# Router logits from the uncentred h1, and an early, split gathering of expert 0's tokens in a fused attention and mixture-of-experts kernel

### What is the reference?

```python
h = h + _L0_attn_ref(_layernorm(h, axis=-1), ...)        # h1
h = h + _L0_ffn_ref(_layernorm(h, axis=-1), Wr, W1, W2)

def _L0_ffn_ref(x, Wr, W1, W2):
    xf = x.reshape(t, d)                                   # t = 8*177, d = 256
    probs = softmax(xf @ Wr)                               # Wr: 256 x 8
    eidx = argmax(probs); p_tok = probs[eidx]
    rank = (tokens before this one with the same eidx)
    keep = rank < cap                                      # cap = 177
    dispatch[eidx, rank] = arange(t)
    xe = xf[dispatch]                                      # 8 x 177 x 256
    ye = relu(xe @ W1[e]) @ W2[e]                          # W1: 256 x 1024, W2: 1024 x 256
    y[dispatch] += ye * p_tok * valid
```

### Which lines change?

The router's weights are centred once on the chip (their mean over the 256 inputs is subtracted), so that the logits can be taken from h1 as it is; the reciprocal deviation comes in as the scale of the exponential alone. h1 is turned by TensorE directly, and the normalised copy is made for batches 6 and 7 only. The first 192 rows of the table (expert 0) are read when batches 0 to 5 are in it, into `far`, and batch 6 is written after that read. The tokens of batches 6 and 7 that belong to expert 0 are added by products of their normalised rows with one-hot tiles of their slots (`hot`), accumulated in PSUM onto the turned `far` rows. `outputs(0)` now stands ahead of `turn_inputs(1)` and `hidden(1)`, expert 1's rows are read first of the eight, and the whole table is read as before for the rest. The constants grow by two blocks (`avg`, `iota`), 305 columns.

```diff
--- before.py
+++ after.py
...
...
-                  ("first", E), ("far", 2), ("tok", 2), ("lneps", 1), ("zero", 1), ("one", 1), ("headmean", P)):
+                  ("first", E), ("far", 2), ("tok", 2), ("lneps", 1), ("zero", 1), ("one", 1), ("headmean", P), ("avg", P), ("iota", CAP)):
...
+        far = flat(Dx[:, :, :])[0:TS, 0:2 * COLS].rearrange("r (t c) -> r t c", t=2)
+        hot = flat(qsg[:, :, :])[0:R, 0:NEAR * 2 * CAP].rearrange("r (n t c) -> r n t c", n=NEAR, t=2)
...
-            for b in range(B):
+            for b in range(B - 1):
                 store_h1(b)
+            for par in range(2):
+                sp.wait_ge(sem["table_io"][par], 16 * (B - NEAR))
+            sp.wait_ge(sem["eDx"], B)
+            sp.dma_start(far, table[0:SLOTS].rearrange("(t r) d -> r t d", t=2)).then_inc(sem["far_in"], 16)
+            store_h1(B - 1)
 
             for par in range(2):
                 sp.wait_ge(sem["table_io"][par], 16 * B)
-            for e in range(E):
+            for e in (1, 0, *range(2, E)):
...
-            def turn_xf(b):
-                pe.wait_ge(sem["xf"], b + 1)
-                turn(ps[:, F2, :], xf, sem["xfT_ps"])
+            def turn_h1(b):
+                pe.wait_ge(sem["h1"], b + 1)
+                turn(ps[:, F2, :], rows[:, b % 2], sem["hT_ps"])
+
+            def router_mean():
+                pe.wait_ge(sem["wts_back"], 48)
+                for k in range(KD):
+                    x = mm(ps[:, C, 0:E], const("avg", P), wrs[:, k, :], k == 0, k == KD - 1)
+                x.then_inc(sem["wr_mean"], 1)
 
             def logits(b):
-                pe.wait_ge(sem["xfT"], b + 1)
+                pe.wait_ge(sem["hT"], b + 1)
                 for t in range(2):
                     for k in range(KD):
-                        x = mm(lgs[:, t * E:(t + 1) * E], xfT[:, k, t * R:(t + 1) * R], wrs[:, k, :],
+                        x = mm(lgs[:, t * E:(t + 1) * E], hT[:, k, t * R:(t + 1) * R], wrs[:, k, :],
                                k == 0, k == KD - 1)
                 x.then_inc(sem["lg_ps"], 1)
...
             turn_embeddings()
-            for i in range(B + 3):
+            step(0)
+            router_mean()
+            for i in range(1, B + 3):
...
+
+            def far_inputs():
+                pe.wait_ge(sem["xe_rows"], 1)
+                for t, (at, n) in enumerate(HALVES):
+                    for k in range(KD):
+                        mm(psB[:, 0, k * CAP + at:k * CAP + at + n], xe[0:n, 0, t, k * P:(k + 1) * P],
+                           cst[0:n, ident_at:ident_at + n], t == 0 and k == 0, False)
+
+            def near_inputs(b):
+                pe.wait_ge(sem["near_oh"], b + NEAR - B + 1)
+                pe.wait_ge(sem["near_xf"], b + NEAR - B + 1)
+                for t, n in enumerate((R, N - R)):
+                    for k in range(KD):
+                        x = mm(psB[:, 0, k * CAP:(k + 1) * CAP], xn2[0:n, b + NEAR - B, t, k * P:(k + 1) * P],
+                               hot[0:n, b + NEAR - B, t, :], False, b == B - 1 and t == 1 and k == KD - 1)
+                if b == B - 1:
+                    x.then_inc(sem["xeT_ps"], 1)
...
-            turn_inputs(0)
+            far_inputs()
+            near_inputs(B - 2)
+            near_inputs(B - 1)
             hidden(0)
-            for e in range(E):
-                if e > 0:
-                    turn_outputs(e - 1)
+            outputs(0)
+            turn_inputs(1)
+            hidden(1)
+            for e in range(1, E):
+                turn_outputs(e - 1)
                 if e + 1 < E:
                     turn_inputs(e + 1)
...
-            def layernorm2(b):
+            def near_rows(b):
                 act.wait_ge(sem["nmr"], b + 1)
                 for t in range(2):
-                    x = nc.scalar.activation(xf[:, t, :], rows[:, b % 2, t, 0:D], ACT.Identity,
+                    x = nc.scalar.activation(xn2[:, b + NEAR - B, t, :], rows[:, b % 2, t, 0:D], ACT.Identity,
                                              bias=rows[:, b % 2, t, C_NMR:C_NMR + 1],
                                              scale=rows[:, b % 2, t, C_RSTD:C_RSTD + 1])
-                x.then_inc(sem["xf"], 1)
-
-            def keep_xfT(b):
-                keep(b, flat(xfT[:, :, :]), ps[:, F2, 0:4 * R], sem["xfT_ps"], sem["xfT"])
+                x.then_inc(sem["near_xf"], 1)
+
+            def keep_hT(b):
+                keep(b, flat(hT[:, :, :]), ps[:, F2, 0:4 * R], sem["hT_ps"], sem["hT"])
 
             def logit_exps(b):
                 act.wait_ge(sem["ldm"], b + 1)
-                fn(rt[:, 1, :], rt[:, 0, :], ACT.Exp, sem["lexp"])
+                act.wait_ge(sem["rstd2"], b + 1)
+                for t in range(2):
+                    x = nc.scalar.activation(rt[:, 1, t * E:(t + 1) * E], rt[:, 0, t * E:(t + 1) * E], ACT.Exp,
+                                             scale=rows[:, b % 2, t, C_RSTD:C_RSTD + 1])
+                x.then_inc(sem["lexp"], 1)
...
                 if route:
                     rstd2(c)
-                    layernorm2(c)
                 if front:
                     keep_S(i)
                 if route:
-                    keep_xfT(c)
+                    keep_hT(c)
+                if route and c >= B - NEAR:
+                    near_rows(c)
...
@@ -860,6 +904,22 @@
                 tt(acc[:, 0, :], acc[:, 1, :], oh[:, 1, :], ALU.add, sem["acc2"])
                 dve.wait_ge(sem["slotsum"], b + 1)
                 tt(slot[:, b % 2, :], rsm[:, 3, :], const("far"), ALU.add, sem["slot"])
+                if b >= B - NEAR:
+                    for t in range(2):
+                        x = nc.vector.tensor_scalar(hot[:, b + NEAR - B, t, :], const("iota"), rsm[:, 3, t:t + 1], None,
+                                                    ALU.is_equal)
+                    x.then_inc(sem["near_oh"], 1)
...
+            def centre_router():
+                dve.wait_ge(sem["wr_mean"], 1)
+                tt(wrs[:, :, :], wrs[:, :, :], ps[:, C, 0:E].unsqueeze(1).to_broadcast([P, KD, E]), ALU.subtract,
+                   sem["wr_centred"])
...
+            def normalise(e, rows_of):
+                for t in range(2):
+                    x = nc.vector.tensor_scalar(xe[:, e % 2, t, :], rows_of[:, t, 0:D], rows_of[:, t, C_RSTD:C_RSTD + 1],
+                                                rows_of[:, t, C_NMR:C_NMR + 1], ALU.mult, ALU.add)
+                x.then_inc(sem["xe_rows"], 1)
+
+            def far_rows():
+                dve.wait_ge(sem["far_in"], 16)
+                dve.wait_ge(sem["QET_ps"], B)
+                normalise(0, far)
...
             def expert_inputs(e):
                 dve.wait_ge(sem["rows_in"][e], 16)
                 wait_count(dve, sem["xeT_ps"], e - 1)
-                for t in range(2):
-                    x = nc.vector.tensor_scalar(xe[:, e % 2, t, :], er[:, e, t, 0:D], er[:, e, t, C_RSTD:C_RSTD + 1],
-                                                er[:, e, t, C_NMR:C_NMR + 1], ALU.mult, ALU.add)
-                x.then_inc(sem["xe_rows"], 1)
+                normalise(e, er[:, e])
...
-            expert_inputs(0)
+            far_rows()
             expert_inputs(1)
+            dve.wait_ge(sem["rows_in"][0], 16)
             expert_targets(0)
...
@@ -1002,10 +1069,13 @@
                 if b == 0:
                     pool.wait_ge(sem["table_clear"], 16)
                 wait_count(pool, sem["table_io"][par], reused(b, par))
+                if b == B - NEAR:
+                    pool.wait_ge(sem["far_in"], 16)
                 nc.gpsimd.tensor_scalar(rows[:, par, :, C_TOK], const("tok"), float(b * N), None, ALU.add
                                         ).then_inc(sem["tokset"], 1)
                 pool.wait_ge(sem["slot"], b + 1)
                 pool.wait_ge(sem["prob"], b + 1)
+                pool.wait_ge(sem["nmr"], b + 1)
...
```

More of the change, by code:

```diff
@@ L36 @@
 MID = R // 2
+NEAR = 2
 CUT = 66
@@ L62 @@
  p_ps p_kept o_ps y1 y0 uT u_ps umax umx pexp Z zz zzb QET_ps QET d0_ps dx_ps d1_ps a0 ax a1 ov_ps
- ogn sq ms_ps ms_ln rms ogT wo_ps h1 stats2 mv2 ln2 rstd2 nmr xf xfT_ps xfT
+ ogn sq ms_ps ms_ln rms ogT wo_ps h1 stats2 mv2 ln2 rstd2 nmr hT_ps hT
  lg_ps lmax ldm lexp lsum prob pick pickmax oh acc1 rank_ps over slotx slotoh slotsum slot acc2 tokset
- go_dispatch go_scatter xe_rows xeT_ps xeT hid_ps hid ye_ps yeT yb_ps yout idx""".split()
+ go_dispatch wr_mean wr_centred near_xf near_oh go_scatter far_in xe_rows xeT_ps xeT hid_ps hid ye_ps yeT yb_ps yout idx""".split()
 def program(nc, patches, txt, tok_w, tok_b, wq, wk, wv, wfg1, wf2, wg2, wo, norm_w, wr, w1, w2, consts, out):
@@ L125, in program @@
         st2 = sb("st2", [R, 2, 6]); mv2 = sb("mv2", [R, 2, 2]); ln2 = sb("ln2", [R, 2])
-        xf = sb("xf", [R, 2, D]); xfT = sb("xfT", [P, KD, 2 * R])
+        xn2 = sb("xn2", [R, NEAR, 2, D]); hT = sb("hT", [P, KD, 2 * R])
         rt = sb("rt", [R, 8, 2 * E]); rsm = sb("rsm", [R, 4, 2])
@@ L221, in turn_embeddings @@
             def turn_embeddings():
```

(35 more changed lines are left out.)

### Where does the old version spend its time?

One profiled execution on the slowest core, in us unless ns is written; L12 is line 12 of the kernel. 1 busy time (PEld: TensorE's weight loads), 2 busy tenths in 40 slices (PEclk: granted clock), 3 DMA queues, 4 the chain that ended last, 5 costly groups with the idle time before them and its releaser, 6 DMA issues.

```text
span 360.7 us, 6820 instructions
## 1 busy us (share of the span) xinstructions
PE 295.2 (82%) x2840; PEld 259.5 (72%) x2840; DVE 175.0 (49%) x391; ACT 152.9 (42%) x279; POOL 128.8 (36%) x104
## 2 busy tenths in 40 slices
PE   3847487999999999999999975773039999999991
PEld 2437367888887888888888864542039999999991
DVE  4121337468888888888878856643020110111100
ACT  1146345357668575675765732312002332222220
POOL 6024415154157556475571544050400111222212
PEclk9998679699999999999999988965559999999997
DMA  7999100000100101001010010101063656761000
GB/s 274 265 373 409 69 0 3 2 1 2 22 2 19 28 0 31 15 14 31 3 28 16 9 37 4 36 9 39 14 179 118 218 186 222 252 206 67 19 14 29
DMA packets 17117, 29.41 MB, mean 82 GB/s; under 512 B 7366, under 2 KB 13114, under 8 KB 15038
## 3 DMA queue, kind: packets, MB, share of 16 engines
q1 hardware_dynamic: 9613, 24.85, 21.0%
q0 software_dynamic: 7040, 2.92, 3.7%
q10 hardware_dynamic: 432, 1.21, 0.9%
HBM read 23.00 MB, written 5.98 MB: 80 GB/s over the span
## 4 chain that ended last, share of the span: by engine, by line
PE 65%; DVE 14%; issue 6%; ACT 5%; DMA 4%; POOL 3%; POOLq 0%; DVEq 0%; ACTq 0%; SPq 0%
PE ps L211 56%; DVE uT L717 5%; PE ps L324 2%; ACT xf L631 2%; DMA table<-rows,slot 2%; DVE PAs L788 2%; PE ps L335 2%; DVE st L809 1%; DMA w1s<-in_tok_w 1%; PE ps L288 1%; PE ps L233 1%; DVE rows L717 1%; ACT S L535 1%; PE ps L508 1%; POOL xn L967 1%
## 5 line engine op out<-in xcount | busy, mean ns | idle before, releaser
L1048 POOL DMA_INDIRECT out<-eDx,ix x16 | 15.4, 963 | 85.0 <-DVE ix L937 70.9
L944 DVE SCALAR_TENSOR_TENSOR eDx<-ps,PAs 96x256 f32<-96x256 f32 (+1 forms) x16 | 7.0, 474 | 75.7 <-PE ps L508 75.7
L1012 POOL DMA_INDIRECT table<-rows,slot x16 | 33.4, 2085 | 27.9 <-issue 27.9
L211 PE MATMUL ps<-gab,w1s 128*128 128x177 f32 x256 | 41.4, 321 | 0.6 <-ACT gab L535 0.6
L211 PEld LDWEIGHTS ps<-gab,w1s 128*128 128x128 f32 x256 | 40.3, 196 | 0.9 <-issue 0.9
L211 PE MATMUL ps<-ST,w2s 128*128 128x177 f32 x256 | 40.2, 314 | 0.0
L211 PEld LDWEIGHTS ps<-ST,w2s 128*128 128x128 f32 x256 | 38.6, 190 | 0.0
L211 PEld LDWEIGHTS ps<-QET,ST 64*89 64x89 f32 (+1 forms) x640 | 25.6, 156 | 7.4 <-DVE QET L717 3.8
L211 PE MATMUL ps<-QET,ST 64*66 64x66 f32 (+2 forms) x640 | 27.6, 239 | 3.6 <-DVE PAs L788 2.2
L717 DVE TENSOR_TENSOR PAs<-ps,maskP 89x1068 f32<-89x1068 f32 x16 | 20.3, 1266 | 17.4 <-PE ps L211 17.1
L967 POOL TENSOR_SCALAR xn<-h,mv,rs 89x256 f32<-89x256 f32 x16 | 21.2, 1326 | 15.4 <-ACT rs L535 15.4
(11 more groups left out here) (126 smaller groups left out, 610.9 us busy)
## 6 DMA issues: line engine op xcount, KB each, us to landing
w1s<-in_w SPq DMA_DIRECT2D x8, 1024.0 KB, 5.3
w2s<-in_w SPq DMA_DIRECT2D x8, 1024.0 KB, 5.5
table<-zero SPq DMA_DIRECT2D x1, 1560.0 KB, 13.3
PAs<-table SPq DMA_DIRECT2D x8, 195.0 KB, 4.3
w2s<-in_patches ACTq DMA_DIRECT2D x2, 588.0 KB, 5.9
w1s<-in_tok_w SPq DMA_DIRECT2D x2, 384.0 KB, 5.8
out<-rows SPq DMA_DIRECT2D x8, 89.0 KB
h<-in_txt SPq DMA_DIRECT2D x1, 704.0 KB
```

Of the source, the lines that this page charges most:

```text
L211: return nc.tensor.matmul(o, lhsT, rhs, start=start, stop=stop)
L1012: nc.gpsimd.indirect_dma_start(out=table, out_offset=bass.IndirectOffsetOnAxis(ap=slot[:, par, t:t + 1], axis=0), in_=rows[:, par, t, :], ...
L1048: nc.gpsimd.indirect_dma_start(out=out_rows, out_offset=bass.IndirectOffsetOnAxis(ap=ix[0:n, e, t:t + 1], axis=0), in_=yo[0:n, e % YB, t, ...
```

### How fast was the old version?

| what | value |
|---|---|
| time, median of 3 runs | 360.49 us (360.26 to 363.97) |
| the profiled execution | 362.52 us, span 360.7 us |
| PE busy | 295.2 us (82%) |
| DVE / ACT / POOL busy | 175.0 / 152.9 / 128.8 us |
| chain that ended last, by engine | PE 65%, DVE 14%, issue 6%, ACT 5%, DMA 4%, POOL 3% |
| chain, lines of the route | ACT xf L631 2%, DMA table<-rows,slot 2% |
| PEclk, slices 24 to 32 of 40 (about 9 us each) | 8 9 6 5 5 5 9 9 9 |

### What did the forecast say?

The prediction took the end as bound by a serial chain from the last batch's h1 to expert 0's first matmul. Its sum was 360.5 - 13.0 + 0.6 - 0.9 + 0.5 = 347.7; it predicted 347.5 us, between 344.5 and 351.

### Faster or slower?

Faster: a run takes 1.4% less time than it did.

The changed kernel took 359.33 us, the median of 20 runs (354.88 to 361.21); the kernel before, run 20 times beside it, took 363.78 us (360.26 to 366.19), so two of the three runs of before that were known ahead of the prediction (360.26 and 360.49 us) lay at the low end. The ratio is 0.9861 with a 95% interval of 0.983 to 0.9892: 1.4% faster, where 3.6% was forecast. It compares the fast executions alone (16 of the changed kernel's 20), and so is not the quotient of the two medians. The profiled execution took 359.21 us, with a span of 357.4 us.

A forecast was written before the change was run, and what follows sets the result against it.

The forecast's parts named there:

- hidden(0), the first layer of expert 0, starting 13 us earlier: At the end of the kernel: expert 0's first layer was to start near 255.3 us instead of 268.2, gaining 13.0 us.
- h1 of the last batch: Start of the end chain: h1 of batch 7 was taken as ready at 243.3 us, as in the kernel before.
- the work between the last slots and hidden(0): Before expert 0: two one-hot tiles 0.5 us, normalising early rows 0.75, four turns 0.9, eight products 2.4, then a copy.
- the slow start of hidden(0): At expert 0's first layer: part of its slow 2.7 us may go, as TensorE works before it; counted as 0.9.
- one 177-column product: In expert 0's added rows: one matmul was taken to cost about 0.30 us at half clock, so eight take 2.4 us.
- the four turns of expert 0's early rows: Between the last slots and hidden(0): TensorE's turns of these rows were priced at 0.9 us.
- the tiles of batch 7: After batch 7's slots: two one-hot tiles were estimated at 0.5 us on the path to hidden(0).
- the second exponential: In the steady steps: splitting the exponential was to lose 0.5 us, counted together with the larger constants.
- the larger constants: The constants' growth was to lose 0.5 us, counted together with the second exponential.
- From the last h1 to the last slots: In batch 7's router: logits were to gain about 2.3 us, putting its slots near 249.9 us instead of 252.1.
- The early read of expert 0's rows: Before expert 0: it needs only batches 0 to 5, written long before, so no wait was counted for it.
- the exposed copy before expert 1: After outputs(0): the turns of expert 1 now follow it, so a copy of 0.6 us was to be exposed.

The follow-up runs named there:

- run 20: Not a run's label: the words say the kernel before was run 20 times beside the changed kernel, unchanged; 363.78 us (360.26 to 366.19).

### Why was the prediction wrong?

The forecast was 347.5 us (344.5 to 351), from hidden(0), the first layer of expert 0, starting 13 us earlier; the changed kernel took 359.33 us beside 363.78 for the one before. The direction was right, the size was not: in the profiles hidden(0) started 5.3 us earlier. Three steps failed. h1 of the last batch was taken to come when it came before; the work between the last slots and hidden(0) was priced too low; and the slow start of hidden(0) was taken to shrink. Against the forecast start of 255.3 us hidden(0) came 7.6 us late, in rounded parts 5.2 by the later h1 and 3.2 by that work, less 0.7 because the slots followed h1 sooner than forecast. Then hidden(0) and outputs(0), expert 0's two layers, with the copy behind them took 1.9 us more than before, where 0.3 less was forecast. Apart from these, the forecast started from 360.5 us, 3.3 us below the later median.

**Main cause: TensorE at half clock.** The change replaces a wait for DMA by work on TensorE, and puts this work where the clock is at 1.2 GHz. With products that nobody reads put into TensorE's waits of the last three steps and before the experts, the changed kernel took 347.17 us and the kernel before 356.97: the change is then worth 9.8 us. Without the filling it was worth 4.45. So 5.3 us of the gain went to half clock. That figure is rough, since four executions of each filled kernel stand behind it: the profiled executions lie 7.2 us apart with the filling and 3.3 without, which makes it 3.9. In the profile of the changed kernel the turns and products for expert 0 took 6.8 us at a granted clock of 0.50, and 3.5 us with the waits filled. hidden(0) ran its first 5.1 us at half clock and took 7.7 us, against 5.06 with the waits filled.

**The term that was mis-sized.** The forecast took one 177-column product to cost 0.30 us at half clock (nine rows in 2.70 us), and so eight of them 2.4 us and the four turns of expert 0's early rows 0.9. But a row of the trace is not a product. hidden(0) is 16 calls and 32 rows: each fp32 product leaves two. At half clock one product therefore costs about 0.6 us, the eight 5.0 us. And the four turns are written as products with the identity, so that they can be accumulated on, and leave eight rows and 2.0 us instead of four and 0.9. Together this is 3.5 us more than forecast on the path. The forecast had priced this work at half clock; by the wrong count its 3.3 us came out near what the twelve take at the full clock, 3.5 us. So these 3.5 us are a part of what half clock took, and not to be added to it. The rows of the changed kernel are:

```profile
255.48 2.00 PE L219 MATMUL ps<-cst,u 96*128 96x96 f32 x8 [2.15 <-DVE u L988]
257.27 5.00 PE L219 MATMUL ps<-qsg,xn 89*128 89x177 f32 x16
262.92 7.69 PE L219 MATMUL ps<-gab,w1s 128*128 128x177 f32 x32 [0.65 <-ACT gab L574]
```

Four turns written as transposes, in the kernel before:

```profile
266.72 0.87 PE ps L476 x4
```

In the Trainium skill, the page "FP8 and Floating Point Precision", section "TensorE Precision Notes", counts four passes for a true fp32 product. The trace shows two rows for each product, and 0.32 us for each at the full clock (16 products of hidden(0) in 5.05 us); no run here has a product of one pass, so the count of four is not tested.

**The step that was left out.** The sum let h1 of batch 7 come at 243.3 us as before. It came at 248.4 us, 5.2 later, by four things in the two profiles: 0.3 us up to the steady steps, 1.3 us in five steady steps, 1.6 us in the step of batch 6's output and 2.0 us in that of batch 7. The 1.6 us are the clock: with the waits filled that step took 21.4 us in both kernels (24.6 and 26.2 without). Of the 2.0 us, 1.6 are the clock again: TensorE's fourteen rows ahead of the ranks began 4.8 us after h1 of batch 6 in both kernels, and took 3.7 us, all of it at half clock, where they took 2.1 us before, mostly at the full clock. About 0.5 are batch 6's one-hot tiles, which VectorE builds between the slots and the product that TensorE's output projection waits for. The forecast had counted the tiles of batch 7 alone. The changed kernel's chain shows both:

```profile
238.38 3.69 PE ps L219 x14
...
242.95 0.03 DVE slot L761
...
242.99 0.52 DVE qsg L909 x2
243.51 0.45 DVE ogT L761
244.00 3.73 PE ps L219 x8
```

The first and the last of the same fourteen rows in the kernel before:

```profile
235.23 0.85 PE L211 MATMUL ps<-sq,cst 128*128 128x356 f32 x2
...
236.99 0.33 PE L211 MATMUL ps<-acc,cst 89*89 89x16 f32 x2
```

Two windows in these stretches, the changed kernel and then the one before:

```profile
240.00:242.00 2.00, 2.00 (x12) 1.95 (x11) 0.00 (x0) 0.38 (x1) 0.21 (x1) 0.50 0.03 8
...
234.00:236.00 2.00, 1.44 (x12) 1.02 (x11) 1.21 (x5) 1.03 (x3) 1.09 (x2) 1.00 0.07 21
```

**The steady steps.** The forecast counted 0.5 us for the second exponential and the larger constants together. The step grew from 23.10 to 23.35 us, 1.3 us in five steps. With one exponential, its scale left out, the step was 23.07 us. The way is through three engines: the forget gates start later on ScalarE, GpSimd's subtraction later with them, and VectorE's addition to uT beside it takes 1.37 us instead of 1.09, ending 0.38 us after that subtraction in both; with GpSimd idle it takes 0.53. In the Trainium skill, the "GPSIMD Engine Reference", section "1. Specifications", says that GpSimd and VectorE contend for SBUF when a VectorE instruction has two SBUF inputs, as this addition has; the rows agree.

**What held.** From the last h1 to the last slots 6.6 us were forecast and 5.9 measured (8.8 before), since the turns no longer wait for the normalised rows. The early read of expert 0's rows was over long before it was wanted (issued at 235.7 us, landed 4.4 us later, wanted at 254.7), and the exposed copy before expert 1 was forecast at 0.6 us and measured at 0.60. The rows of expert 1 were normalised at about 269.0 us and wanted at 275.4, so the table was never what was waited for. That part of hidden(0)'s slow start would go, because TensorE works before it, was forecast as a gain of 0.9 us; the slow start grew instead.

**By parts.** The split gathering alone, with the router as before, gave a ratio of 0.9867 to the kernel before, as much as the whole change (0.9861). The router's part alone gave 1.0038 (0.9996 to 1.008): it comes to nothing, since it wins 2.4 us behind the last h1 and lets that h1 come 3.0 us later.

The differences of the two profiles, stage by stage from the start to the end, close: +0.3 +1.3 +1.6 +2.0 -2.9 -7.5 +1.9 +0.1 = -3.2 us, against 3.3 us between the spans of 360.7 and 357.4 us; the rest is rounding.

Open: why the clock stayed at half through 6.8 us of turns and products with TensorE busy for 6.78 of them, and for 5.1 us more of hidden(0), while in the kernel before it rose 2.7 us into hidden(0), after no more than 0.9 us of turns. No run separates this. In the Trainium skill, "TensorE: Matmul & The Clock Gate", section "What's actually happening", says that the array is throttled by default and that activity releases it; this stretch fits that only in part.

### What carries over to other kernels?

When a change trades a wait on DMA for work on TensorE, price the work at the clock of that stretch, and ask what the granted clock will be just after it; the same change was worth 4.45 us with TensorE idle in its last waits and 9.8 us with them filled. Count the rows of the trace against the calls in the program before taking a row's duration for that of a product: in fp32 a product leaves two, a transpose one. And a small instruction added to an engine that looks idle (here 0.27 us on ScalarE, 0.5 us on VectorE) is paid in full if a longer chain through the other engines starts behind it.

### What did the runs show of the hardware?

Products that nobody reads, put into TensorE's waits of the last three steps and before the experts, made both kernels faster: 363.8 to 357.0 us before the change and 359.3 to 347.2 us after it. The time of one and the same program goes with the clock: single runs of the changed kernel took 354.88 us at a mean granted clock of 0.927 and 359.8 us at 0.899. And 24 fp32 rows, which kept TensorE busy for 6.78 of 6.80 us, ran at a granted clock of 0.50 from the first to the last.
